# Six of sixteen half SwiGLU slices between the shared halves and the routed blocks

## The edit

The loads of slices 4 to 6 (three more than before) are issued ahead of the block loads. Units 4 to 9 run on TensorE, ScalarE and VectorE between the shared units and the blocks; the banks are added to `acc` once before the blocks, behind unit 9 instead of unit 3, and the running sum starts anew at units 10 and 11 instead of 4 and 5. Units 10 to 19 run behind the blocks. The gathered results of tiles 0 to 3 are added at units 13, 15, 17 and 19, those of tiles 4 to 7 behind the last unit.

```diff
+EARLY = SHARED + 6
...
 # SyncE
-            for e in range(4):
+            for e in range(7):
                 dense_load(e)
...
-            for e in range(4, SH + ESW):
+            for e in range(7, SH + ESW):
                 dense_load(e)
...
 # TensorE, dense_down
-   start=u % SHARED < 2 and u < SHARED + 2 and c % 2 == 0 and i == 0
+   start=u in (0, 1, EARLY, EARLY + 1) and c % 2 == 0 and i == 0
...
             dense_units(0, SHARED)
+            pe.wait_ge(s_yh, 4)
+            dense_units(SHARED, EARLY)
...
             pe.wait_ge(s_byc, BLOCKS)
-            pe.wait_ge(s_yh, 4)
-            dense_units(SHARED, UNITS)
+            dense_units(EARLY, UNITS)
...
 # ScalarE, behind dense_hi(2) and dense_hi(3)
+            for u in range(SHARED, EARLY):
+                dense_silu(u)
+                e = u // 2
+                if u % 2 == 0 and 4 <= e + 1 < SH + ESW:
+                    dense_hi(e + 1)
...
-            for u in range(SHARED, UNITS):
+            for u in range(EARLY, UNITS):
                 dense_silu(u)
...
 # VectorE, behind dense_lo(2) and dense_lo(3)
+            for u in range(SHARED, EARLY):
+                dense_h(u)
+                e = u // 2
+                if u % 2 == 0 and 4 <= e + 1 < SH + ESW:
+                    dense_lo(e + 1)
...
-            add_banks(SHARED)
+            add_banks(EARLY)
...
-            ADDED = {8: 0, 10: 1, 12: 2, 14: 3, 15: 4, 17: 5, 18: 6, 19: 7}
-            for u in range(SHARED, UNITS):
+            ADDED = {13: 0, 15: 1, 17: 2, 19: 3}
+            for u in range(EARLY, UNITS):
                 dense_h(u)
...
                 if u in ADDED:
                     add_results(ADDED[u])
+            for t in range(4, TT):
+                add_results(t)
             add_banks(UNITS)
```

More of the change, by code:

```diff
@@ L997, in dense_down @@
                         last = mm(yb[:, (c % 2) * D:(c % 2 + 1) * D], h[0:f, u % 2, c * P:(c + 1) * P],
-                                  w[0:f, 4 * f:4 * f + D], start=u % SHARED < 2 and u < SHARED + 2 and c % 2 == 0 and i == 0, stop=True,
+                                  w[0:f, 4 * f:4 * f + D], start=u in (0, 1, EARLY, EARLY + 1) and c % 2 == 0 and i == 0, stop=True,
                                   skip_group_check=True)
```

## The computation

```python
def _L1_attn_ref(x, w_qkv, w_swiglu, w_out):
    ...                                    # q, k, v; w = exp(k)
    y = sigmoid(q) * (cumsum(w * v) / (cumsum(w) + 1e-06))
    u, g = split(y @ w_swiglu.T)           # 256 -> 2 x 1024
    return x + u * silu(g) @ w_out.T       # 1024 -> 256

def _L1_ffn_ref(x, ...):
    scores = sigmoid(x @ gate_w)           # 32 experts of 96, top 6
    routed = sum over the top 6 of weight * (silu(x @ wg) * (x @ wu)) @ wd
    shared = silu(x @ sg) * (x @ su) @ sd  # 192 = 2 x 96
    return routed + shared

x = x + _L1_attn_ref(xn, ...) + _L1_ffn_ref(xn, ...)
```

## The kernel as it stood

| | before |
|---|---|
| time, median of 2 runs | 1197.48 us (1196.77 to 1198.19) |
| profiled execution's own time | 1201.47 us |
| its span | 1199.6 us |
| mean granted clock | 0.9 |
| PE busy | 977.9 us (82%) |
| DVE busy | 672.7 us (56%) |
| ACT busy | 372.7 us (31%) |
| POOL busy | 457.3 us (38%) |

### Profiler output for the unedited kernel

One profiled execution on the slowest core, in us unless ns is written; L12 is line 12 of the kernel. 1 busy time (PEld: TensorE's weight loads), 2 busy tenths in 40 slices (PEclk: granted clock), 3 DMA queues, 4 the chain that ended last, 5 costly groups with the idle time before them and its releaser, 6 DMA issues.

```text
span 1199.6 us, 18168 instructions
## 1 busy us (share of the span) xinstructions
PE 977.9 (82%) x5513; PEld 828.7 (69%) x5513; DVE 672.7 (56%) x1327; ACT 372.7 (31%) x1110; POOL 457.3 (38%) x437
## 2 busy tenths in 40 slices
PE   4658749899989989998997797886593658988994
PEld 4647539688878978896976585675483447777884
DVE  4397405654555465546647756752642955443586
ACT  2111323244324323431431431413264124444220
POOL 3167757035304612450463482411128710000375
PEclk8667969999989989999999898989686779999997
DMA  5700027046406613650651221100463234554433
GB/s 208 322 1 1 2 77 201 14 138 200 123 25 186 201 47 92 201 165 0 164 150 48 63 87 35 44 1 1 165 248 112 90 105 138 154 159 150 128 114 105
DMA packets 77083, 133.96 MB, mean 112 GB/s; under 512 B 12961, under 2 KB 48930, under 8 KB 75746
## 3 DMA queue, kind: packets, MB, share of 16 engines
q1 hardware_dynamic: 60674, 98.66, 25.5%
q0 software_dynamic: 16352, 34.59, 10.2%
HBM read 91.18 MB, written 42.03 MB: 111 GB/s over the span
## 4 chain that ended last, share of the span: by engine, by line
PE 53%; DVE 16%; issue 11%; POOL 10%; DMA 6%; ACT 3%; SPq 1%; DVEq 1%; POOLq 0%; ACTq 0%
PE bank L652 8%; PE bank L705 7%; POOL listed L497 6%; PE bank L730 5%; PE bank L777 5%; DMA wv<-rows 4%; PE bank L755 3%; PE bank L899 3%; PE bank L1032 2%; PE bank L799 2%; PE bank L870 2%; PE bank L694 2%; PE bank L719 2%; PE bank L802 2%; POOL qk L610 1%
## 5 line engine op out<-in xcount | busy, mean ns | idle before, releaser
L481 POOL DMA_INDIRECT room<-xn_rows,stage x138 | 126.2, 914 | 270.6 <-PE bank L694 235.3
L610 POOL DMA_INDIRECT qk<-y_rows,slot_i x48 | 49.0, 1020 | 174.4 <-issue 166.3
L705 PE MATMUL bank<-xgT,room 128*128 128x192 f32 x520 | 96.6, 329 | 0.7 <-ACT xgT L1104 0.7
L705 PEld LDWEIGHTS bank<-xgT,room 128*128 128x128 f32 x520 | 89.1, 192 | 6.0 <-issue 0.9
L539 POOL DMA_INDIRECT room<-y_rows,stage x64 | 64.0, 999 | 64.7 <-DVE acc L1494 45.9
L1476 DVE TENSOR_TENSOR masked<-bank,causal 128x256 f32<-128x256 f32 x128 | 53.4, 420 | 55.0 <-PE bank L755 54.7
L497 POOL DMA_INDIRECT listed<-token_id,slot_i x64 | 67.6, 1056 | 25.4 <-issue 19.2
L1165 ACT ACTIVATE th<-bank 128x512 f32<-128x512 f32 x32 | 19.1, 598 | 172.2 <-PE bank L652 169.1
L1483 DVE COPY y_sb<-bank 96x512 f32<-96x512 f32 x64 | 43.9, 687 | 48.2 <-PE bank L777 48.2
L870 PE MATMUL bank<-v_sb,masked 128*128 128x128 f32 x256 | 51.8, 290 | 22.9 <-DVE masked L1476 15.1
L1032 PE MATMUL bank<-wres,wv 128*128 x320 | 68.9, 339 | 0.2 <-ACT wv L1271 0.2
(11 more groups left out here) (288 smaller groups left out, 2625.0 us busy)
## 6 DMA issues: line engine op xcount, KB each, us to landing
room<-in_w SPq DMA_DIRECT2D x68, 384.0 KB, 3.8
y_rows<-y_sb SPq DMA_DIRECT2D x64, 192.0 KB
rows<-pbd SPq DMA_DIRECT2D x10, 1024.0 KB, 16.9
wres<-in_w SPq DMA_DIRECT2D x4, 2560.0 KB, 20.0
wv<-rows SPq DMA_DIRECT2D x80, 128.0 KB, 2.2
y_rows<-vv SPq DMA_DIRECT2D x80, 128.0 KB, 1.7
wvg_sb<-in_wvg SPq DMA_DIRECT2D x8, 512.0 KB, 5.6
wqks_sb<-in_wqks SPq DMA_DIRECT2D x8, 384.0 KB, 5.2
```

Source lines behind the costliest of these rows:

```text
L481: g.indirect_dma_start(xg[0:HC, slot, h, :], None, xn_rows, bass.IndirectOffsetOnAxis(ap=stage[0:HC, col + h:col + h + 1], axis=0)).then_i ...
L610: g.indirect_dma_start(yg1[:, t % 2, k, :], None, y_rows1, bass.IndirectOffsetOnAxis(ap=slot_i[:, t, k:k + 1], axis=0)).then_inc(s_yg1[t % ...
L705: last = mm(GU[:, gu * CAP:(gu + 1) * CAP], wex[:, slot, w:w + P], xgT[:, par, k, :], start=k == 0, stop=k == KD - 1)
```

## Measured

New time over old: 1.0166, so slower.

| | before | after |
|---|---|---|
| time, median | 1197.48 us (2 runs) | 1218.21 us (2 runs, 1215.62 to 1220.81) |
| ratio | | 1.0166, 95% interval 1.0124 to 1.0208 |
| profiled execution's own time; span | 1201.47; 1199.6 us | 1215.62; 1213.1 us |
| mean granted clock | 0.9 | 0.9 |

Timed again beside 19 runs of the kernel before, the changed kernel took 1220.77 us (4 runs) against 1199.92 us: 1.0174, interval 1.0149 to 1.0199. It is 20.9 us slower. Single executions of either kernel spread over 5 to 6 us, so a pair of spans (here 13.5 us apart) says less than the medians.

What follows compares the result with a forecast made beforehand. It took GpSimd's 48 gathers, which start only after the last block is stored, to set the end. Blocks pushed 27 us, 2 won back, 4 won at the end: 1197.5 + 25 - 4 = 1218.5 us, range 1211 to 1225.

Steps and rivals of the forecast that it cites:

- The units can't fill the shared stage: Ahead of the blocks: the six moved half slices need y, ready at 966.9 us, so they go in a row behind it.
- The push is 27 us: Between y and the routed blocks: six half slices move the first block's start from 972.3 to about 999 us.
- Its terms: Ahead of the blocks: 25.4 us of half slices, 2 slow clock, 1.5 last down's wait, 1.2 two additions, 1.2 issue.
- The blocks win back 2 us: At the blocks' start: no longer starting on a cold clock returns some 2 us, leaving 25 us of the push.
- The gathers set the end: Behind the blocks: GpSimd's 48 gathers end last, about 63 us with issue, though TensorE has 25.4 us less work.
- The end wins 4 us: Behind the blocks: the first gathered tile is added one half earlier, so about half of 8.1 us of waiting goes.
- The rival: Among the blocks: early row loads keep ahead, blocks start 1.41 us apart, not 1.77; 28 us less; chance of faster 0.03.
- 25 - 4 = 21: Whole kernel: 25 us of push left after the blocks' gain, less 4 us won at the end, added to 1197.5 us.

## Review

### Why the prediction of 1218.5 us held

The main cause: the six half slices stand in a row between `y` and the routed blocks and push the blocks by 27.6 us, while what they leave behind the blocks was mostly hidden under GpSimd's 48 gathers, which by the code can't start before the last block is stored. With those six units left out altogether the kernel took 1195.16 us, only 4.8 us less than before (1199.92 us); with them ahead of the blocks it took 1220.77 us, 25.6 us more than without them.

The parts of the sum, one by one:

- *The units can't fill the shared stage, as `y` is ready only at 966.9 us.* Right. In the changed kernel `y` was complete at 963.77 us, and the first unit's product began at 964.73.
- *The push is 27 us.* Measured: 27.6 and 27.7 us in two traces. Its terms held too: the slow clock at the start cost 2.3 us where 2 us were put (8.20 us for the first two up products against 5.87 us behind the blocks), the last down product waited 1.17 us for its input where 1.5 us were put, two additions took 1.29 us and the issue 1.20 us.
- *The blocks win back 2 us because they no longer start on a cold clock.* This step failed. Behind the last early unit TensorE is idle for 2.54 us, while VectorE adds the banks and, by the code, the block offsets are loaded (1.20 us of issue), and the granted clock falls again just behind the first transpositions (0.50 from 997.73 to 999.4 us). The first block instructions of the changed kernel, from the timeline:

```profile
996.72 0.63 PE L1025 MATMUL bank<-ident,wv 128*128 128x128 f32 x4 [2.54 <-issue]
997.73 1.65 PE L1035 MATMUL bank<-wres,wv 128*128 x4 [0.38 <-ACT wv L1278]
...
1001.09 0.82 PE L1035 MATMUL bank<-wres,wv 128*128 x4
```

and of the kernel before:

```profile
972.26 1.09 PE L1022 MATMUL bank<-ident,wv 128*128 128x128 f32 x4 [11.55 <-issue]
973.51 1.64 PE L1032 MATMUL bank<-wres,wv 128*128 x4 [0.17 <-ACT wv L1271]
```

  The transpositions took 0.63 us against 1.09, but the first four products took 1.65 us, as long as before (1.64), and 0.82 us later on. What was won is about 0.5 us: the first products at the full clock begin 4.37 us behind the first block's start, against 4.82 us before. The blocks stage as a whole took 137.6 and 137.9 us after, and 135.7 to 141.9 us in four traces whose order ahead of the blocks was that of before: no difference that the change made can be seen.
- *The gathers set the end, not TensorE's units.* Right, and shown twice: leaving out 25 us of units behind the blocks saved 4.8 us, and adding the first four gathered tiles one unit earlier in the kernel before, nothing else, saved 4.4 us (1195.55 against 1199.92 us). As the kernel without the units has the earlier additions too, some 0.4 us of the 4.8, less than the noise of the medians, is left for the units' work.
- *The end wins 4 us, half of GpSimd's 8.1 us of waits.* This term was too small. The 8.1 us were not spread evenly: 5.64 us of them were the one wait that the first gathered tile's addition ended, and placing it one unit (4.2 us of TensorE) earlier, where by the code no weight split (0.95 us) runs ahead of it, took away 5.15 us of it (0.49 us left). 5.5 us of the waits went in all (8.1 to 2.6 us), and the stretch from the first to the last gather fell from 69.7 and 69.9 us in two traces of before to 63.7 us. The start of the first gather behind the blocks came 0.4 to 0.7 us sooner.
- *The rival: should loads issued early keep ahead for all 80 blocks, the time would be 1190 us.* It didn't happen: the blocks still averaged 1.72 us (137.64 us for 80), and TensorE waited 10.6 us for row loads among them, against 13.0 and 10.1 us in two traces before.

So the sum came out this close by luck, because two terms missed in opposite ways: 27.6 of push, nothing sure from the blocks, about 6.6 off at the end (6.1 from the gathers' stage, 0.5 from its start) make 21, where 25 - 4 = 21 was forecast and 20.9 us is the difference of the medians. A 2 us gain that wasn't there stood against 2.6 us that had been left out of the end.

The gathers form one row: the 48 records stand on GpSimd's engine alone, 1.25 us from start to start where nothing holds them (1179.91 to 1181.16 us). No run here issued them in another way. The Trainium skill, "DMA: Bandwidth & Descriptors", section "Issuing engine by pattern", has indirect transfers issued from GpSimd; the trace agrees, with all 48 on POOL. The Trainium skill, "Perfetto Trace Analysis", section "DMA Instruction — SWDGE (GPSIMD)", says that the record of such a transfer ends when the descriptors are written, not when the data has moved. The trace agrees: the record of the last gather ended at 1202.53 us (1201.58 + 0.95), and the addition that waits for it began at 1204.39.

### What to carry to other kernels

Work moved off a stage is worth only what that stage's last-ending chain loses: behind the blocks TensorE's 25 us were hidden under a chain of gathers, and ahead of the blocks the same 25 us stood bare. Ask of a filler whether there is a hole where it is put; here its input became ready 5 us before the next stage could start, and with additions and issue still to come behind the filler even that hole took nothing up: two units, 8.5 us of TensorE's work at the full clock, pushed the blocks by 10.7 us. To shorten an end set by a chain of gathers, free its buffers sooner: one changed list of places for the additions gave 4.4 us, without moving any matrix work. Before a total of waits is shared out, look at the single waits: one of four held 5.64 of the 8.1 us.

### What had not been expected of the hardware

After some 24 us of matrix work at a granted clock of 1.00 (970 to 994.2 us), TensorE was idle for 2.54 us, transposed for 0.63 us and waited 0.38 us; the granted clock then was 0.50, 1.2 GHz, and the first two blocks' products ran slowly (1.65 and 1.34 us for four, 0.82 from the third on). Among the blocks the same was seen behind single waits of 2.20 to 2.38 us for row loads in three traces (four products took up to 1.47 to 1.49 us there). And 80 blocks in the same order took from 135.7 to 141.9 us in four executions, so a difference of 4 us in that stage between two traces proves nothing.
